# Four-layer graph network: where the inverse roots of the layernorms are computed, and who normalises the first one

## The chip, the cores and the metric

The kernel runs on all 8 cores of one Trainium2 chip. Every core executes the same program on its own 8 of the 64 graphs; the cores don't talk to each other. The metric is the device time in microseconds (us) of the slowest core. Engines are called PE (TensorE), DVE (VectorE), ACT (ScalarE), POOL (GpSimd) and SP (SyncE, which here only issues DMAs).

## The reference

The input `x` is 64 graphs x 128 nodes x 128 features, and one 128x128 adjacency matrix `adj` serves all graphs. Four layers follow each other, each with a residual and a layernorm without learned weights:

```
def _layernorm(x, axis=-1, eps=1e-05):
    return (x - mean(x)) / sqrt(var(x) + eps)

x = _layernorm(x + L0(x))   # graph attention over 256 edges, 4 heads
x = _layernorm(x + L1(x))   # two relu(adj @ x @ W + b) steps, then LSTM sweeps over windows of 1, 2, 3 and 4 nodes
x = _layernorm(x + L2(x))   # two graph convolutions with relu, (x + h) / 2
x = _layernorm(x + L3(x))   # softmax attention of the nodes, masked by adj and causal
```

All of it is in fp32. What matters here is `1 / sqrt(var + eps)`: one number for each node of each graph, 128 partitions x 4 values for a group of four graphs.

## The kernel before

A core's 8 graphs are two groups (`g` = 0, 1) of four (`GRP`), and a group's activations are one tile of 128 partitions x 512 floats: `x1` after the first layernorm, `x2`, `x3` after the next two. PSUM is used as eight banks of 128x512, four for each group (`bank(g, k)`). Each engine has its own list of instructions, written out by hand in the order in which they run; semaphores are the only link between lists. An engine that waits holds up all that is queued behind the wait. There is no planner.

**Layernorm** `j` (0 to 3) of group `g`: DVE takes `bn_stats` of four 128x128 tiles and `bn_aggr` of each (`moments_of`, L1018 and L1021), then an inverse root is computed, then four `tensor_scalar` instructions subtract the mean and multiply by `rstd` (L1039), one for each graph. PE starts on a graph's tile when it is written.

The inverse root has two forms. For `j` = 0 and 1, DVE adds epsilon (`var_eps`, L1026) and POOL raises to the power -0.5 (L377). For `j` = 2 and 3, ACT takes a square root (`root_of`, L862) and DVE a reciprocal (L1031). In the last layernorm DVE also makes `shift` = -mean * rstd (L1163), and ACT normalises six of the eight result tiles with `Identity(scale * x + shift)` (L870), DVE two (L1168).

**Table sets.** ACT evaluates its functions from a table set that has to be loaded; the loads are placed by hand. Before: natural_log at the start (for one Ln of `adj`, L743), exp_and_others ahead of the attention softmax of the first layer (L778), which also holds Tanh for the LSTM, sqrt_and_others (L884), exp_and_others again (L888), sqrt_and_others again (L893). Copy, Relu and Identity are in every set that is used.

**From the first layernorm to the LSTM.** PE issues nine matmuls on a constant tile that keep it busy (`keep_warm`, L420), then two bias products (L562), then `ax1 = adj @ x1` for both groups (L408, one wait for each x1 tile, each group followed by one product at L568), `h1` (L408), `ah1` (L408), `h2` (L579). ACT copies each group of `ax1`, `h1` (with Relu) and `ah1` out of PSUM (L795), and writes `h_all` with Relu (L803). LSTM: PE products L589, ACT gates with Tanh L810 and L819, DVE cell arithmetic.

**After the LSTM.** Second layernorm, read from PSUM; `new_x2(1)` waits for POOL. Then ACT and DVE share the copies: `keep_x2T` and `three_x2` on ACT, `keep_ax2` on DVE. Third layernorm out of `u_s`. PE then transposes `x3`, makes queries (L675), scores (L680), and so on to the result. ACT's list there is: load sqrt set, root(2,0), keep_x3T(0), root(2,1), load exp set, keep_queries(0) (`q`), exponentials, keep_pT(0), load sqrt set, keep_pT(1), root(3,0), result(0), root(3,1), result(1).

Of the kernel before, what the change touches and what calls it, by code (L numbers as in the profile page):

```python
# [25 lines left out]
P = 128  # L26
GRP = 4
# [5 lines left out]
WARM_UP = 12  # L33
KEEP_WARM = 9
STRIP = 32
# [10 lines left out]
def build(nc, B, E, HEADS, SKIPS, xt, xn, idx, w_q, early, late, lstm_w, lbias, row_bias, const, out):  # L46
# [16 lines left out]
    with ctx:  # L63
        def sb(name, shape, dt=F32):
            return ctx.enter_context(nc.sbuf_tensor(name, shape, dt))
# [8 lines left out]
        def sb_early(name, shape, dt=F32):  # L74
# [97 lines left out]
            for n, at in zip(later, places + [None] * len(later))]  # L172
# [6 lines left out]
        moments = sb("moments", [P, 4, G, GRP, 2])  # L179
        var_eps = sb("var_eps", [P, 4, G, GRP])  # L180
        mhalf = sb("mhalf", [P, GRP])
        rstd = sb("rstd", [P, 4, G, GRP])
        root = sb("root", [P, 2, G, GRP])
        shift = sb("shift", [P, G, GRP])


        names = ("warm_ok s_idx s_wq s_early s_late s_x0 s_rows s_const s_lb swide_ok rbhi_ok u_ok x2w_ok pn_ok "
                 "ident_ok ones_ok iota_ok mask_ok heads_ok own_dve own_pool var_ok rstd_ok perm_ok onehot_ok "
                 "row_ok sorted_ok ends_ok src_ok logadj_ok log_mm logrow_ok picked_ok one_mm one_ok reset_ok apad_ok q_mm qhi_ok qlo_ok "
                 "z_mm z_ok l_ok v_mm vhi_ok v_ok logit_mm diff_ok exp_ok ext_mm ext_ok total_mm vd_mm wv_ok y_mm y_ok r1_mm "  # L190
                 "x1_ok ax1_mm ax1_ok h1_mm h1_ok ah1_mm ah1_ok h2_mm h2_ok rs_mm rs_ok rsrows_ok w3_mm w3_ok "
                 "bias_ok half_ok lws_ok even3_ok even4_ok l_gate l_ig l_f l_cell l_tanh l_h r2_mm x2_ok x2T_mm x2T_ok ax2_mm ax2_ok "
# [7 lines left out]
        def bank(g, k):  # L200
            return ps[:, 4 * g + k, :]
# [8 lines left out]
        def by_batch(ap):  # L210
            return ap.rearrange("p (b n) -> p b n", b=GRP)
# [14 lines left out]
        def batches(g):  # L226
            return slice(g * GRP, (g + 1) * GRP)
# [90 lines left out]
        def _(pool):  # L318
# [54 lines left out]

            def inverse_roots(j):
                for g in range(G):
                    pool.wait_ge(S["var_ok"], G * j + g + 1)
                    nc.gpsimd.tensor_tensor(rstd[:, j, g, :], var_eps[:, j, g, :], mhalf[:],  # L377
                                            ALU.pow).then_inc(S["rstd_ok"], 1)

            def spread_even_nodes(g):  # L380
# [11 lines left out]

            inverse_roots(0)
            for g in range(G):
                spread_even_nodes(g)
            inverse_roots(1)


        @block.tensor
        def _(pe):  # L400
            mm = nc.tensor.matmul

            def project(dst, src_s, w, start=True, ready=None, g=0):
# [162 lines left out]
            for g in range(G):  # L566
                project(bank(g, 2), x1[:, g, :], adjT, ready="x1_ok", g=g).then_inc(S["ax1_mm"], 1)
                mm(bank(g, 1), rb_rows[:, 1, :], per_group_row(rs_plain[:]), start=True, stop=False,  # L568
                   skip_group_check=True)
            for g in range(G):  # L570
                pe.wait_ge(S["ax1_ok"], g + 1)
                project(bank(g, 3), ax1[:, g, :], wg0, start=False).then_inc(S["h1_mm"], 1)
# [44 lines left out]
            for k, g in UNITS:  # L617
                p, s = STEPS[k][:2]
                before = 0 if p == 1 else nth(k - s - 1, g)
                if p == 1:  # L620
                    pe.wait_ge(S["h2_ok"], g + 1)
# [115 lines left out]
        def _(act):  # L737
# [4 lines left out]

            nc.scalar.preload_act_table_set("natural_log")  # L743
            act.wait_ge(S["ones_ok"], 1)
# [56 lines left out]
            for g in range(G):  # L801
# [56 lines left out]

            def root_of(j, g):

                act.wait_ge(S["mv_ok"], G * (j - 2) + g + 1)
                activation(root[:, j - 2, g, :], moments[:, j, g, :, 1], ACT.Sqrt,  # L862
                           bias=ln_eps[:, j - 2:j - 1]).then_inc(S["root_ok"], 1)

            load_set = nc.scalar.preload_act_table_set

            def result(g):
# [7 lines left out]

            keep_x2T(0)
            three_x2(0)
            relu_h1(0)
# [16 lines left out]
            root_of(3, 0)  # L895
            result(0)
            root_of(3, 1)
            result(1)
# [3 lines left out]
        def _(dve):  # L902
# [112 lines left out]
            def moments_of(j, g, src):  # L1015

                for b in range(GRP):
                    m = v.bn_stats(stats[:, j, g, b, :], src(b))  # L1018
                done(m)
                for b in range(GRP):  # L1020
                    m = v.bn_aggr(moments[:, j, g, b, :], stats[:, j, g, b, :])  # L1021
                if j >= 2:
                    m.then_inc(S["mv_ok"], 1)
                    return
                done(m)
                v.tensor_scalar(var_eps[:, j, g, :], moments[:, j, g, :, 1], LN_EPS, None,  # L1026
                                ALU.add).then_inc(S["var_ok"], 1)

            def inverse_root(j, g):
                dve.wait_ge(S["root_ok"], G * (j - 2) + g + 1)  # L1030
                done(v.reciprocal(rstd[:, j, g, :], root[:, j - 2, g, :]))  # L1031

            def normalise(j, g, src, dst, ok):
                if j < 2:
                    dve.wait_ge(S["rstd_ok"], G * j + g + 1)
                else:
                    inverse_root(j, g)
                for b in range(GRP):
                    v.tensor_scalar(tile(dst, b), src(b), moments[:, j, g, b, 0:1], rstd[:, j, g, b:b + 1],  # L1039
                                    ALU.subtract, ALU.mult).then_inc(S[ok], 1)  # L1040

            def layernorms(j, at, ready, dst, ok):

                for g in range(G):
                    dve.wait_ge(S[ready], g + 1)
                    moments_of(j, g, tiles(at(g)))
                for g in range(G):
                    normalise(j, g, tiles(at(g)), dst[:, g, :], ok)

            layernorms(0, lambda g: bank(g, 1), "r1_mm", x1, "x1_ok")  # L1050

# [48 lines left out]
            for unit in UNITS:  # L1100
                new_cell(*unit)
                new_h(*unit)
                if unit == UNITS[-2]:
                    dve.wait_ge(S["r2_mm"], 1)
                    moments_of(1, 0, tiles(bank(0, 2)))

            def moments_when(j, g, src, ready):
# [34 lines left out]

            def new_x2(g):
                normalise(1, g, tiles(bank(g, 2)), x2[:, g, :], "x2_ok")

            def new_x3(g):
                normalise(2, g, tiles(u_s[:, g, :]), x3[:, g, :], "x3_ok")

# [11 lines left out]
            def shift_for_result(g):  # L1160

                inverse_root(3, g)
                v.scalar_tensor_tensor(out=shift[:, g, :], in0=moments[:, 3, g, :, 0], scalar=-1.0,  # L1163
                                       in1=rstd[:, 3, g, :], op0=ALU.mult, op1=ALU.mult).then_inc(S["shift_ok"], 1)

# [97 lines left out]
```

## Time and profile before

| | us |
|---|---|
| time, median of 3 runs (119.84 to 120.08) | 119.93 |
| the profiled execution's own time | 120.21 |
| its span on the slowest core (cores: 117.3 to 118.3) | 118.3 |
| PE busy | 107.4 (91%) |
| DVE busy | 69.8 (59%) |
| ACT busy | 66.7 (56%) |
| POOL busy | 16.6 (14%) |
| chain that ended last, by engine | PE 58%, DVE 24%, ACT 12%, issue 2% |

The span runs from the first to the last instruction of one core; the execution's own time holds in addition what lies around it (here 1.9 us). "Busy" is time in which an engine executes. The chain that ended last is the run of instructions, followed back from the last one, each of which was released by the one before; only time on it moves the end. In the timeline a row gives the start, the duration, the engine, the line, the operation, what it writes and reads, how often it ran, and in brackets how long the engine had been idle before it and who released it.

### The profile page before, as it was taken

To read this page: it belongs to the slowest core of one execution; us is meant where nothing else is said; L and a number is where in the kernel's file an instruction comes from. 1 tells how busy PE (TensorE), PEld (TensorE's weight loads), DVE (VectorE), ACT (ScalarE), POOL (GpSimd) and SP (SyncE) were. 2 spreads that over 40 slices of the span, in tenths; PEclk is the share of its full clock that TensorE was granted. 3 is DMA by queue.
4 is the path that set the end of the run, shared out by engine and by line. 5 is a ranking of instruction groups with operands and counts; after the bars stand their busy time and mean duration, and the time that the engine had idled before them with its cause. 6 is when DMAs were issued, how large, how long until landed. Compare 5 with 4: busy or idle time off the path is not lost.

```text
span 118.3 us, 1823 instructions; the slowest of 8 cores (117.3 to 118.3 us)
## 1 busy us (share of the span) xinstructions
PE 107.4 (91%) x647; PEld 82.9 (70%) x647; DVE 69.8 (59%) x245; ACT 66.7 (56%) x166; POOL 16.6 (14%) x42
## 2 busy tenths in 40 slices
PE   6999989999899998999899989998899997999910
PEld 2398767795795456889899979986847853585700
DVE  0853984999900155263767475567972088679670
ACT  4047975040266797566768767864335363657671
POOL 6945400003300036100000000003030000000000
PEclk9999999999999999999999999999999999999996
DMA  4799970000000000000000000000000000000013
GB/s 80 181 313 301 326 252 0 0 3 0 0 6 0 0 3 0 0 0 0 0 6 0 0 0 0 0 6 0 3 0 0 0 0 0 0 6 0 0 51 126
DMA packets 2312, 4.91 MB, mean 42 GB/s; under 512 B 512, under 2 KB 896, under 8 KB 2304
## 3 DMA queue, kind: packets, MB, share of 16 engines
q1 hardware_dynamic: 2016, 4.74, 13.0%
q8 instruction: 5, 0.08, 0.3%
q10 hardware_dynamic: 288, 0.07, 0.3%
q14 instruction: 3, 0.02, 0.1%
HBM read 4.28 MB, written 0.52 MB: 41 GB/s over the span
## 4 chain that ended last, share of the span: by engine, by line
PE 58%; DVE 24%; ACT 12%; issue 2%; ACTq 0%; DVEq 0%
PE ps L589 20%; PE ps L408 10%; PE ps L420 4%; DVE stats L1018 4%; ACT gate_t L810 4%; DVE wv L983 2%; PE ps L700 2%; DVE moments L1021 2%; PE ps L467 2%; PE ps L680 2%; ACT tanh_c L819 2%; PE ps L429 2%; PE ps L611 2%; PE ps L651 2%; PE ps L579 2%
## 5 line engine op out<-in xcount | busy, mean ns | idle before, releaser
L810 ACT ACTIVATE gate_t<-ps,gate_bias 128x128 f32<-128x128 f32 (+3 forms) x72 | 25.3, 421 | 5.0 <-PE ps L589 4.5
L589 PE MATMUL ps<-hid,lw 128*128 128x128 f32 (+2 forms) x96 | 15.2, 307 | 0.5 <-DVE hid L1076 0.4
L589 PEld LDWEIGHTS ps<-hid,lw 128*128 128x128 f32 x96 | 13.4, 191 | 1.5 <-DVE hid L1076 1.1
L589 PE MATMUL ps<-h_all,lw 128*128 128x256 f32 (+1 forms) x40 | 11.9, 450 | 0.0
L377 POOL TENSOR_TENSOR rstd<-var_eps,mhalf 128x4 f32<-128x4 f32 x4 | 4.1, 1016 | 52.4 <-DVE var_eps L1026 52.4
L589 PEld LDWEIGHTS ps<-h_all,lw 128*128 128x128 f32 x40 | 7.5, 188 | 4.5 <-issue 3.3
L819 ACT ACTIVATE tanh_c<-gate_t 128x128 f32<-128x128 f32 (+2 forms) x18 | 6.2, 344 | 7.1 <-DVE gate_t L1066 6.2
L1058 DVE SCALAR_TENSOR_TENSOR gate_t<-gate_t 128x512 f32<-128x512 f32 (+3 forms) x8 | 3.7, 457 | 10.3 <-ACT gate_t L810 10.3
L420 PE MATMUL ps<-warm 128*128 128x512 bf16 x23 | 8.0, 511 | 1.1 <-DVE warm L912 1.1
L589 PE MATMUL ps<-h_quads,lw 128*128 128x128 f32 x60 | 7.9, 278 | 0.5 <-DVE h_quads L1076 0.5
L589 PEld LDWEIGHTS ps<-h_quads,lw 128*128 128x128 f32 x60 | 7.2, 192 | 0.9 <-DVE h_quads L1076 0.9
L589 PE MATMUL ps<-h_thirds,lw 128*128 128x168 f32 x44 | 7.2, 311 | 0.3 <-DVE h_thirds L1076 0.3
L1061 DVE SCALAR_TENSOR_TENSOR input_gated<-gate_t 128x128 f32<-128x128 f32 (+2 forms) x12 | 3.9, 326 | 5.6 <-ACT gate_t L810 5.6
L589 PEld LDWEIGHTS ps<-h_thirds,lw 128*128 128x128 f32 x44 | 6.7, 188 | 0.7 <-issue 0.6
L1076 DVE SCALAR_TENSOR_TENSOR hid<-gate_t,tanh_c 128x128 f32<-128x128 f32 (+2 forms) x12 | 3.9, 328 | 4.9 <-ACT tanh_c L819 4.9
L420 PEld LDWEIGHTS ps<-warm 128*128 128x128 bf16 x23 | 2.7, 122 | 5.3 <-issue 3.3
L1018 DVE BATCH_NORM_STATS2 stats<-ps 128x6 f32<-128x128 f32 x24 | 5.3, 285 | 1.3 <-PE ps L700 0.9
L1039 DVE TENSOR_SCALAR x<-ps,moments,rstd 128x128 f32<-128x128 f32 x16 | 5.4, 403 | 0.4 <-POOL rstd L377 0.4
L408 PE MATMUL ps<-we,x 128*128 128x128 f32 x32 | 4.8, 292 | 0.3 <-DVE x L1039 0.3
L408 PEld LDWEIGHTS ps<-we,x 128*128 128x128 f32 x32 | 4.4, 192 | 0.9 <-DVE x L1039 0.8
L408 PEld LDWEIGHTS ps<-wl,h1T 128*128 128x128 f32 x32 | 4.0, 191 | 1.0 <-issue 1.0
L856 ACT ACTIVATE p<-ps,nmax 128x128 f32<-128x128 f32 x8 | 2.8, 365 | 3.3 <-DVE nmax L1128 3.3
(198 smaller groups left out, 208.4 us busy)
## 6 DMA issues: line engine op xcount, KB each, us to landing
lw<-lstm_w SPq DMA_DIRECT2D x3, 512.0 KB, 10.5
wl<-late SPq DMA_DIRECT2D x1, 704.0 KB, 9.8
xT<-xt SPq DMA_DIRECT2D x2, 256.0 KB, 4.6
x<-xn SPq DMA_DIRECT2D x1, 512.0 KB, 6.9
out<-o_s SPq DMA_DIRECT2D x2, 256.0 KB, 2.1
we<-early SPq DMA_DIRECT2D x1, 256.0 KB, 4.8
lw<-lstm_w SPq DMA_DIRECT2D x1, 256.0 KB, 7.2
rb<-row_bias SPq DMA_DIRECT2D x1, 192.0 KB, 5.9
```

The lines of the kernel that those rows point to most:

```text
L377: nc.gpsimd.tensor_tensor(rstd[:, j, g, :], var_eps[:, j, g, :], mhalf[:], ALU.pow).then_inc(S["rstd_ok"], 1)
L408: m = mm(tile(dst, b), tile(src_s, b), w, start=start, stop=True, skip_group_check=not start)
L420: mm(at, warm[:], per_group_row(warm[:]), start=True, stop=True)
L589: m = mm(gate_at(k, g, q), lw[:, mat, q, :], h, start=opens and opens_bank(k, q), stop=True, skip_group_check=True)
L810: m = activation(gate_out(k, g, q), gate_at(k, g, q), ACT.Tanh, scale=0.5 if p == 1 else 0.25, bias=gate_bias[:, p - 1, q:q + 1])
L819: activation(tanh_of(k, g), cell_of(k, g), ACT.Tanh, scale=0.5).then_inc(S["l_tanh"], 1)
L856: activation(tile(p3[:, g, :], b), tile(bank(g, 2), b), ACT.Exp, bias=nmax[:, r:r + 1], accum_out=rowsum[:, r:r + 1]).then_inc(S["p_ok"], 1)
L1018: m = v.bn_stats(stats[:, j, g, b, :], src(b))
L1039: v.tensor_scalar(tile(dst, b), src(b), moments[:, j, g, b, 0:1], rstd[:, j, g, b:b + 1], ALU.subtract, ALU.mult).then_inc(S[ok], 1)
L1058: v.scalar_tensor_tensor(out=cell, in0=i, scalar=1.0, in1=gg, op0=ALU.add, op1=ALU.mult).then_inc(S["l_cell"], 1)
L1061: v.scalar_tensor_tensor(out=input_gated[:, g, 0:w], in0=i, scalar=1.0, in1=gg, op0=ALU.add, op1=ALU.mult)
L1076: return v.scalar_tensor_tensor(out=out, in0=one, scalar=1.0, in1=other, op0=ALU.add, op1=ALU.mult)
```

## The change

- The inverse root is computed on ACT as `exp(-0.5 * ln(var + eps))`: two activations of 128x4 with a wait between them. This replaces POOL's power for `j` = 0 (both groups) and for `j` = 1, group 1, and ACT's square root with DVE's reciprocal for `j` = 2 and 3. Only (1, 0) stays with POOL.
- ACT's table sets are now natural_log at the start, natural_log_exp_and_others ahead of the first softmax (instead of exp_and_others), exp_and_others after `h_all` of group 0 and before the first LSTM gate, and natural_log_exp_and_others after the last LSTM tanh. The three later loads are gone.
- First layernorm: DVE normalises group 0 only. ACT normalises group 1 (`Identity` with scale and shift); DVE makes `x1_shift` between the second and third tile of group 0. DVE then copies `ax1` of group 0 out of PSUM, ACT that of group 1.
- `h_all` of group 1 is written by DVE (`max` with 0) instead of by ACT.
- `keep_warm` ahead of the first layernorm issues 6 matmuls instead of 9.

The core of the diff:

```
-KEEP_WARM = 9
+KEEP_WARM = 6
...
-            inverse_roots(0)
             for g in range(G):
                 spread_even_nodes(g)
-            inverse_roots(1)
+            pool.wait_ge(S["var_ok"], 1)
+            nc.gpsimd.tensor_tensor(rstd[:, 1, 0, :], var_eps[:], mhalf[:], ALU.pow).then_inc(S["powered_ok"], 1)
...
-            nc.scalar.preload_act_table_set("exp_and_others")
+            load_set("natural_log_exp_and_others")
...
             evacuate(y_s, 0, "y_mm", "y_ok")
-            evacuate(ax1, 2, "ax1_mm", "ax1_ok")
+            def inverse_root(j, g, n):
+                act.wait_ge(S["mv_ok"], G * j + g + 1)
+                activation(log_var[:, j, g, :], moments[:, j, g, :, 1], ACT.Ln,
+                           bias=ln_eps[:, 0:1] if j == 2 else ln_eps[:, 1:2]).then_inc(S["root_ok"], 1)
+                act.wait_ge(S["root_ok"], n)
+                activation(rstd[:, j, g, :], log_var[:, j, g, :], ACT.Exp, scale=-0.5).then_inc(S["rstd_ok"], 1)
+
+            inverse_root(0, 0, 1)
+            inverse_root(0, 1, 2)
+            act.wait_ge(S["x1shift_ok"], 1)
+            for b in range(GRP):
+                activation(tile(x1[:, 1, :], b), tile(bank(1, 1), b), ACT.Identity, bias=x1_shift[:, b:b + 1],
+                           scale=rstd[:, 0, 1, b:b + 1]).then_inc(S["x1s_ok"], 1)
+            act.wait_ge(S["ax1_mm"], 2)
+            copy(ax1[:, 1, :], bank(1, 2)).then_inc(S["ax1_ok"], 1)
             evacuate(h1, 3, "h1_mm", "h1_ok", ACT.Relu)
             evacuate(ah1, 0, "ah1_mm", "ah1_ok")
-            for g in range(G):
-                act.wait_ge(S["h2_mm"], g + 1)
-                activation(h_all[:, batches(g), :], by_batch(bank(g, 1)), ACT.Relu).then_inc(S["h2_ok"], 1)
+            act.wait_ge(S["h2_mm"], 1)
+            activation(h_all[:, batches(0), :], by_batch(bank(0, 1)), ACT.Relu).then_inc(S["h2_ok"], 1)
+            load_set("exp_and_others")
...
             for unit in UNITS:
                 gates(*unit)
                 squash(*unit)
+            load_set("natural_log_exp_and_others")
...
             keep_x2T(0)
+            inverse_root(1, 1, 3)
             three_x2(0)
...
             keep_n2(1)
-            load_set("sqrt_and_others")
-            root_of(2, 0)
+            inverse_root(2, 0, 4)
             keep_x3T(0)
-            root_of(2, 1)
-            load_set("exp_and_others")
+            inverse_root(2, 1, 5)
             keep_queries(0)
             exponentials(0)
             exponentials(1)
             keep_pT(0)
-            load_set("sqrt_and_others")
             keep_pT(1)
-            root_of(3, 0)
+            inverse_root(3, 0, 6)
             result(0)
-            root_of(3, 1)
+            inverse_root(3, 1, 7)
             result(1)
...
-            layernorms(0, lambda g: bank(g, 1), "r1_mm", x1, "x1_ok")
+            for g in range(G):
+                dve.wait_ge(S["r1_mm"], g + 1)
+                moments_of(0, g, tiles(bank(g, 1)))
+            dve.wait_ge(S["rstd_ok"], 1)
+            for b in range(GRP):
+                if b == 2:
+                    dve.wait_ge(S["rstd_ok"], 2)
+                    minus_mean(0, 1, x1_shift[:]).then_inc(S["x1shift_ok"], 1)
+                normalise_tile(0, 0, b, tiles(bank(0, 1)), x1[:, 0, :]).then_inc(S["x1_ok"], 1)
+            dve.wait_ge(S["ax1_mm"], 1)
+            v.tensor_copy(ax1[:, 0, :], bank(0, 2)).then_inc(S["ax1v_ok"], 1)
+            dve.wait_ge(S["h2_mm"], 2)
+            v.tensor_scalar(h_all[:, batches(1), :], by_batch(bank(1, 1)), 0.0, None, ALU.max).then_inc(S["h2v_ok"], 1)
```

## Rows read from the trace of the kernel before

**Rows 1.** The chain that ended last in order of time: start us, us, what.
```profile
29.71 0.32 DVE x L1039
...
100.50 1.28 ACT L888
```

**Rows 2.** Timeline, 15 to 36 us: the first layernorm; columns as explained above.
```profile
28.39 1.04 POOL L377 TENSOR_TENSOR rstd<-var_eps,mhalf 128x4 f32<-128x4 f32 x1 [14.82 <-DVE var_eps L1026]
...
28.93 0.82 PE L562 MATMUL ps<-rb_rows,rs_rows 128*128 128x512 f32 x2
29.13 0.38 DVE L1021 BATCH_NORM_AGGREGATE moments<-stats 128x2 f32<-128x6 f32 x4
29.54 0.17 DVE L1026 TENSOR_SCALAR var_eps<-moments 128x4 f32<-128x4 f32 x1
29.62 2.64 DVE L1039 TENSOR_SCALAR x<-ps,moments,rstd 128x128 f32<-128x128 f32 x8
...
31.56 0.60 ACT L795 ACTIVATE ax<-ps 128x512 f32<-128x512 f32 x1 [5.44 <-PE ps L408]
...
32.87 1.95 PE L408 MATMUL ps<-wl,ax 128*128 128x128 f32 x16
```

**Rows 3.** Timeline, 34 to 62 us: ACT from h_all to the first gates.
```profile
37.62 0.60 ACT L803 ACTIVATE h_all<-ps 128x512 f32<-128x512 f32 x1 [0.32 <-PE ps L579]
...
39.55 1.49 ACT L810 ACTIVATE gate_t<-ps,gate_bias 128x512 f32<-128x512 f32 x2 [0.45 <-PE ps L589]
...
41.21 0.69 ACT L810 ACTIVATE gate_t<-ps,gate_bias 128x512 f32<-128x512 f32 x1 [0.17 <-PE ps L589]
```

**Rows 4.** Groups of ACT by shape: count, busy us, mean ns, idle before.
```profile
L819 ACT ACTIVATE tanh_c<-gate_t 128x128 f32<-128x128 f32 x8 | 2.5, 309 | 3.0 <-DVE gate_t L1066 2.8
L819 ACT ACTIVATE gate_t<-gate_t 128x512 f32<-128x512 f32 x2 | 1.3, 630 | 0.1
L870 ACT ACTIVATE o_s<-ps,shift,rstd 128x128 f32<-128x128 f32 x6 | 2.3, 455 | 0.9 <-DVE shift L1163 0.9
```

**Rows 5.** Timeline, 76 to 86 and 84 to 119 us: second layernorm.
```profile
82.75 0.35 ACT L827 COPY w3T<-ps 128x256 f32<-128x256 f32 x1
...
85.08 0.60 ACT L831 ACTIVATE x2T<-ps 128x512 f32<-128x512 f32 x1 [1.98 <-PE ps L414]
85.34 0.38 DVE L1021 BATCH_NORM_AGGREGATE moments<-stats 128x2 f32<-128x6 f32 x4
85.98 0.69 DVE L1113 COPY ax<-ps 128x512 f32<-128x512 f32 x1
...
87.05 1.37 DVE L1039 TENSOR_SCALAR x<-ps,moments,rstd 128x128 f32<-128x128 f32 x4 [0.38 <-POOL rstd L377]
...
87.92 0.88 PE L414 MATMUL ps<-ident,x 128*128 128x128 f32 x4
...
88.63 1.06 PE L408 MATMUL ps<-we,x 128*128 128x128 f32 x8
```

**Rows 6.** Timeline, 84 to 119 us: third layernorm of group 1 to the first scores.
```profile
100.12 1.13 PE L675 MATMUL ps<-x3T,w3T 128*128 128x512 f32 x2 [0.69 <-ACT x3T L831]
100.19 0.30 ACT L862 ACTIVATE root<-moments,ln_eps 128x4 f32<-128x4 f32 x1
...
100.73 1.11 DVE L1039 TENSOR_SCALAR x<-u_s,moments,rstd 128x128 f32<-128x128 f32 x4
...
101.80 0.60 ACT L831 ACTIVATE q<-ps 128x512 f32<-128x512 f32 x1
...
102.45 1.16 PE L680 MATMUL ps<-x3T,q 128*128 128x128 f32 x8 [0.22 <-ACT q L831]
```

**Rows 7.** Timeline, 84 to 119 us: ACT around the third removed load.
```profile
109.25 1.28 ACT L893 ACT_TABLE_LOAD   x1
...
110.92 0.60 ACT L831 ACTIVATE pT<-ps 128x512 f32<-128x512 f32 x1 [0.39 <-PE ps L414]
```

**Rows 8.** Timeline, 0 to 15 and 76 to 86 us: PE's clock level and a pause.
```profile
1.11 5.30 PE L420 MATMUL ps<-warm 128*128 128x512 bf16 x12 [1.11 <-DVE warm L912]
...
83.22 1.16 PE L611 MATMUL ps<-half_ident,h_quads 128*128 128x128 f32 x8 [0.81 <-DVE h_quads L1076]
```

More of the change, by code:

```diff
@@ L179, in build @@
         moments = sb("moments", [P, 4, G, GRP, 2])
-        var_eps = sb("var_eps", [P, 4, G, GRP])
+        var_eps = sb("var_eps", [P, GRP])
         mhalf = sb("mhalf", [P, GRP])
         rstd = sb("rstd", [P, 4, G, GRP])
-        root = sb("root", [P, 2, G, GRP])
-        shift = sb("shift", [P, G, GRP])
+        log_var = sb("log_var", [P, 4, G, GRP])
+        shift = sb("shift", [P, 2, GRP])
+        x1_shift = sb("x1_shift", [P, GRP])
         names = ("warm_ok s_idx s_wq s_early s_late s_x0 s_rows s_const s_lb swide_ok rbhi_ok u_ok x2w_ok pn_ok "
-                 "ident_ok ones_ok iota_ok mask_ok heads_ok own_dve own_pool var_ok rstd_ok perm_ok onehot_ok "
+                 "ident_ok ones_ok iota_ok mask_ok heads_ok own_dve own_pool var_ok powered_ok x1s_ok x1shift_ok rstd_ok perm_ok onehot_ok "
                  "row_ok sorted_ok ends_ok src_ok logadj_ok log_mm logrow_ok picked_ok one_mm one_ok reset_ok apad_ok q_mm qhi_ok qlo_ok "
                  "z_mm z_ok l_ok v_mm vhi_ok v_ok logit_mm diff_ok exp_ok ext_mm ext_ok total_mm vd_mm wv_ok y_mm y_ok r1_mm "
-                 "x1_ok ax1_mm ax1_ok h1_mm h1_ok ah1_mm ah1_ok h2_mm h2_ok rs_mm rs_ok rsrows_ok w3_mm w3_ok "
+                 "x1_ok ax1_mm ax1_ok ax1v_ok h2v_ok h1_mm h1_ok ah1_mm ah1_ok h2_mm h2_ok rs_mm rs_ok rsrows_ok w3_mm w3_ok "
                  "bias_ok half_ok lws_ok even3_ok even4_ok l_gate l_ig l_f l_cell l_tanh l_h r2_mm x2_ok x2T_mm x2T_ok ax2_mm ax2_ok "
@@ L566, in _ @@
             for g in range(G):
-                project(bank(g, 2), x1[:, g, :], adjT, ready="x1_ok", g=g).then_inc(S["ax1_mm"], 1)
+                project(bank(g, 2), x1[:, g, :], adjT, ready=("x1_ok", "x1s_ok")[g]).then_inc(S["ax1_mm"], 1)
                 mm(bank(g, 1), rb_rows[:, 1, :], per_group_row(rs_plain[:]), start=True, stop=False,
                    skip_group_check=True)
-            for g in range(G):
-                pe.wait_ge(S["ax1_ok"], g + 1)
+            for g, ready in enumerate(("ax1v_ok", "ax1_ok")):
+                pe.wait_ge(S[ready], 1)
                 project(bank(g, 3), ax1[:, g, :], wg0, start=False).then_inc(S["h1_mm"], 1)
@@ L740, in _ @@
             act.dma_start(cst[:], const).then_inc(S["s_const"], 16)
-            nc.scalar.preload_act_table_set("natural_log")
+            load_set = nc.scalar.preload_act_table_set
+            load_set("natural_log")
             act.wait_ge(S["ones_ok"], 1)
@@ L857, in exponentials @@
                                accum_out=rowsum[:, r:r + 1]).then_inc(S["p_ok"], 1)
[L859 to L865, printed above, removed]
             def result(g):
@@ L1021, in moments_of @@
                     m = v.bn_aggr(moments[:, j, g, b, :], stats[:, j, g, b, :])
[L1022 to L1031, printed above, removed]
+                m.then_inc(S["mv_ok"], 1)
@@ L1033, in normalise, with normalise_tile @@
+            def normalise_tile(j, g, b, src, dst):
+                return v.tensor_scalar(tile(dst, b), src(b), moments[:, j, g, b, 0:1], rstd[:, j, g, b:b + 1],
+                                       ALU.subtract, ALU.mult)
             def normalise(j, g, src, dst, ok):
[L1034 to L1037, printed above, removed]
                 for b in range(GRP):
-                    v.tensor_scalar(tile(dst, b), src(b), moments[:, j, g, b, 0:1], rstd[:, j, g, b:b + 1],
-                                    ALU.subtract, ALU.mult).then_inc(S[ok], 1)
@@ L1042, in layernorms, with minus_mean @@
[L1042 to L1048, printed above, removed]
-            layernorms(0, lambda g: bank(g, 1), "r1_mm", x1, "x1_ok")
+                    normalise_tile(j, g, b, src, dst).then_inc(S[ok], 1)
+            def minus_mean(j, g, out):
+                return v.scalar_tensor_tensor(out=out, in0=moments[:, j, g, :, 0], scalar=-1.0, in1=rstd[:, j, g, :],
+                                              op0=ALU.mult, op1=ALU.mult)
@@ L1105, in _ @@
                     moments_of(1, 0, tiles(bank(0, 2)))
+                    dve.wait_ge(S["mv_ok"], G + 1)
+                    v.tensor_scalar(var_eps[:], moments[:, 1, 0, :, 1], LN_EPS, None, ALU.add).then_inc(S["var_ok"], 1)
             def moments_when(j, g, src, ready):
@@ L1143, in new_x2 @@
             def new_x2(g):
+                if g == 0:
+                    dve.wait_ge(S["powered_ok"], 1)
+                else:
+                    dve.wait_ge(S["rstd_ok"], 3)
                 normalise(1, g, tiles(bank(g, 2)), x2[:, g, :], "x2_ok")
             def new_x3(g):
+                dve.wait_ge(S["rstd_ok"], 4 + g)
                 normalise(2, g, tiles(u_s[:, g, :]), x3[:, g, :], "x3_ok")
@@ L1160, in shift_for_result @@
             def shift_for_result(g):
-                inverse_root(3, g)
-                v.scalar_tensor_tensor(out=shift[:, g, :], in0=moments[:, 3, g, :, 0], scalar=-1.0,
-                                       in1=rstd[:, 3, g, :], op0=ALU.mult, op1=ALU.mult).then_inc(S["shift_ok"], 1)
+                dve.wait_ge(S["rstd_ok"], 6 + g)
+                minus_mean(3, g, shift[:, g, :]).then_inc(S["shift_ok"], 1)
             def half_of_result(g):
```

7 lines of the change are left out of this document (1 added, 6 removed).

## The prediction

> **What bounds the kernel now.** I read the page's busy shares and its chain first: PE is busy most of the span and leads the chain, so time can be won only where the chain leaves PE or where PE waits. Then the chain in order of time, to find those places near the changed lines: the first layernorm, where DVE carries it alone until x1 is written, and the load L888, which stands on the chain with all of its 1.28 us [rows 1]. The timeline around each place then shows which instruction was waited for last. There are four places: the first layernorm [rows 2], the start of the LSTM [rows 3], the second layernorm of group 1 [rows 5], and the third of group 1 with ACT's list behind it [rows 6]. A fifth is the tail, where the two activations take the place of root and reciprocal. In between PE issues without a pause, and what is won ahead of such a stretch is kept through it.
>
> **Prices.** Ln with a bias column is the same form as the root: 0.30 us [rows 6]. An Exp of 128x4 without a bias column is not in the trace. The nearest form is the tanh without one: 309 ns for 128 elements and 630 ns for 512 [rows 4], so 0.84 ns an element, and 309 - 124 x 0.84 = 205 ns at four. I take 0.21; the upper bound is the root's 0.30, the lower the 0.17 of DVE's 128x4 instruction [rows 2]. The wait of ACT on its own semaphore is not shown either. A wait of DVE on its own semaphore costs 0.03 (aggr ends at 29.51, var_eps starts at 29.54 [rows 2]); I take 0.03, with 0 and 0.10 as ends. So mean-and-variance ready to rstd usable is 0.30 + 0.03 + 0.21 + 0.03 = 0.57 us. POOL's power took 1.04 alone [rows 2]. Root and reciprocal took 100.73 - 100.19 = 0.54 [rows 6].
>
> **First layernorm: -0.61.** The POOL result for group 0 was there at 28.39 + 1.04 = 29.43, but DVE reached x only at 29.62, behind its own queue [rows 2]. That queue loses two var_eps instructions. The first stood between group 0's moments and group 1's statistics, for some 0.16, so group 1's aggr runs from about 28.97 to 29.35 instead of 29.13 to 29.51. The second stood between aggr and x: var_eps started 0.08 ahead of x (29.54, 29.62), so instructions of DVE overlap by that much, and x can now start at 29.35 - 0.08 = 29.27. Its tiles follow at a pitch of (2.64 - 0.40) / 7 = 0.32 (0.40 being one tile). ACT starts Ln for group 1 at 29.38 and rstd is there at 29.95; DVE, whose second tile leaves the pipe just then, computes x1_shift (0.17) and goes on: the last tile of group 0 ends at about 30.77, was 29.62 + 3 x 0.32 + 0.40 = 30.98. ACT starts on group 1 at 30.15. Six such tiles took 455 ns each [rows 4], four in a row 1.50 us, so they end at 31.65; DVE's last ended at 29.62 + 2.64 = 32.26 [rows 2]. PE took up h1 at 32.87, 0.61 after that tile. With the same tail it takes it up at 31.65 + 0.61 = 32.26. The other thing h1 needs is ax1 of group 0: its copy could start at 31.56 [rows 2], now 0.21 earlier, and lasts 0.69 on DVE [rows 5] instead of 0.60, so it is there at 32.04, before it is needed. Bounds: -0.45 (Exp at 0.30, own wait at 0.10) to -0.7. From 32.87 PE issues sixteen and then more matmuls without a pause to the first LSTM gates, so 0.61 arrives there whole.
>
> **Fewer warm-up matmuls: 0.** They lie beside DVE's moments. Three at 0.21 less, PE is through with L562 at about 29.1 instead of 29.75 [rows 2] and waits for the first x tile, at 29.7. That is 0.6 to 0.9 us of pause (the end or the issue of L562), which replaces one of 0.33 to 0.5. The question is the clock, below.
>
> **Start of the LSTM: 0, just.** In the old times h_all of group 0 ended at 38.22 and the first gate began at 39.55 [rows 3]. With h_all of group 1 gone to DVE (idle there, with its next work behind the gates), a load of 1.28 fits from 38.22 to 39.51: 0.04 to spare. Behind that the second gate of the pair has about 0.17 and the third another 0.17 of idle before it [rows 3], so some 0.4 us of lateness would still not reach the chain.
>
> **End of the LSTM: 0.** The second new load starts where the copy of w3T started, 82.75, or 0.1 behind it; it ends at about 84.13, the copy at 84.48, and ACT was idle to 85.08 [rows 5]: cover 0.60. PE needs w3T only before group 1, near 87.
>
> **Second layernorm, group 1: -0.27.** Moments are ready at 85.72; ACT is through with x2T(0) at 85.68, so rstd is there at about 86.3. DVE first copies ax2 until 86.67 and then starts x2 there, not at 87.05 where POOL released it [rows 5]. That is 0.38 for DVE. PE's transposes began at 87.92 only because PE was busy, and the last waited for the last x tile (88.42); now the four run in 0.11 each, and L408 follows at 88.36 instead of 88.63 [rows 5]. three_x2(0) moves 0.6 later on ACT, in front of h1T, which starts at 87.9: covered. Bounds -0.1 to -0.38. PE then issues without a pause to the convolution's end.
>
> **Third layernorm and the attention: -0.32.** Group 0: 0.57 against 0.54 and a DVE that is busy anyway; 0. The load L884 stood in an idle ACT; 0. Group 1: x3 starts 0.03 later (100.76) and its last tile ends at 101.87. ACT's load of 1.28 between root and q is gone: the query product ends at 100.12 + 1.13 = 101.25, Exp at 100.73, so q starts at 101.28 instead of 101.80 and ends at 101.88 [rows 6]. The gain is not 0.52: next late are PE's transposes of x3(1), which stand before the scores in its list. The last starts at 101.91, and the scores some 0.2 later, at 102.13 instead of 102.45. The rest, a ping-pong of PE, DVE and ACT, shifts as it is. Bounds -0.2 to -0.45. The load L893 ended at 110.53 and ACT was idle for another 0.39 behind it [rows 7]; its removal is worth 0.
>
> **Tail: +0.06.** Two inverse roots on the chain, 0.03 each; 0.3 if Exp and own wait are at their upper ends.
>
> Sum: -0.61 - 0.27 - 0.32 + 0.06 = -1.14. Against the profiled execution's own 120.21 (span 118.3 plus 1.9 around it) that is 119.07. That execution is 0.28 above the median of the runs, so the forecast for the median is 119.93 - 1.14 = 118.8.
>
> A rule weighed: the load L888 began at 100.50, right behind the root's end at 100.49, and q began at 101.80, right behind the load's end [rows 1, 6]. So a switch of sets costs 1.28 here and nothing around it. The Trainium skill (ScalarE: Activation LUTs, What ACT_TABLE_LOAD costs) has each switch cost about 1.38 us of drain on top of the load's 1.28. By that rule the time would be the first rival's, below. The trace doesn't agree with it.
>
> **Rivals.**
> 1. *A new load costs more than its 1.28 where it now stands, so that it is the bound.* As a mechanism of this kernel: the loads stand directly before work that PE releases, with 0.4 us of cover (LSTM start) and 0.60 (LSTM end); it decides from there. If each were twice its length, the first would delay the third gate by 1.28 - 0.4 = 0.9 and the second x2T(0) by 0.68, of which some 0.6 reaches PE: -1.14 + 0.9 + 0.6 = +0.36, 120.3, slower. For it: the cover at the first gate is nominally 0.04. Against: three loads in the trace lie flush with their neighbours at 1.28 [rows 1, 7].
> 2. *PE falls to its lower clock in the pause before x1.* The row at the start shows the level: twelve matmuls of 512 columns in 5.30 us, 0.43 each, is 1.2 GHz, half of what the later rows show [rows 8]. If it fell there and came back after as long as at the start, PE's some 5 us up to the first gates would be doubled for most of it: +3.5 net of the gain, about 122.3. Against: a pause of 0.81 at 83.22 changed nothing, its eight matmuls taking 1.16 as elsewhere [rows 8].
> 3. *Less is kept: the joints bind.* Exp at 0.30 and ACT's own wait at 0.10 at each use, and ACT's tiles of x1 later by as much: -0.45 - 0.1 - 0.2 + 0.3 = -0.45, 119.5. For it: seven inverse roots with a wait in the middle, of which no row exists.
> 4. *The change gives nothing, as PE's total sets the time.* 119.9. Against: each of the three gains sits where the trace shows PE idle or waiting.
>
> **How the numbers follow.** Forecast 75% (118.4 to 119.2), rival 3 13%, rival 1 5%, rival 2 3%, rival 4 4%. The range 118.3 to 119.5 runs from the sum of the favourable bounds (-0.7 - 0.38 - 0.45 = -1.53, so 118.4, and 0.1 for the run's scatter) to rival 3. No change means within 0.2%, 0.24 us, about what a measurement of this kernel can tell. Faster 0.89 (forecast, rival 3 and a little of 4), same 0.05, slower 0.06.
>
> **What would show it.** x1 of group 1 written by ACT about 0.6 before the old 32.26, and h1 at about 32.26 against 32.87. The load after h_all ends before the first gate is ready, and gate 3 is released by PE. x2(1) starts right behind DVE's copy of ax2. The scores (L680) start some 0.3 closer to their x3 tiles, with no ACT release on them. All PE groups of L589 keep their mean durations. The prediction is wrong if the chain shows a load of ACT, or ACT's Exp waits beyond 0.6 us from the moments, or the matmuls after the pause take twice their time.

## The result and the profile after

The changed kernel takes 119.25 us (median of 15 runs, 119.07 to 119.93) against 120.16 us for the kernel before, timed beside it (15 runs). The ratio is 0.992, 95% interval [0.991, 0.994]: 0.9 us faster. Timed again later beside another pair it came out at 0.992 [0.989, 0.995]. The forecast was 118.8, from a median of 119.93 and a gain of 1.14; the gain was 0.9 by the runs and 1.08 by the two traces, taken from the first statistics of the first layernorm to the last result tile.

The page after: span of the profiled core, then busy us and share by engine, then the chain that ended last.

```profile
span 117.3 us, 1817 instructions; the slowest of 8 cores (116.0 to 117.3 us)
...
PE 105.9 (90%) x644; PEld 82.0 (70%) x644; DVE 68.7 (59%) x237; ACT 68.0 (58%) x177; POOL 14.0 (12%) x39
...
PE 56%; DVE 20%; ACT 13%; DMA 5%; issue 2%; SPq 1%; ACTq 0%; DVEq 0%
```

ACT took on 1.3 us of work and DVE gave up 1.1, but the shares say little: PE's is 90%, where it was 91%. The places have to be compared one by one. The first is the first layernorm, in the timeline of after (start us, duration, engine, line, what; in brackets the idle time before it and who ended it).

```profile
28.23 0.81 PE L557 MATMUL ps<-rb_rows,rs_rows 128*128 128x512 f32 x2
28.40 0.20 ACT L801 ACTIVATE rstd<-log_var 128x4 f32<-128x4 f32 x1
28.84 0.38 DVE L1024 BATCH_NORM_AGGREGATE moments<-stats 128x2 f32<-128x6 f32 x4
29.14 0.70 DVE L1028 TENSOR_SCALAR x<-ps,moments,rstd 128x128 f32<-128x128 f32 x2
29.25 0.30 ACT L798 ACTIVATE log_var<-moments,ln_eps 128x4 f32<-128x4 f32 x1 [0.65 <-DVE moments L1024]
29.57 1.60 PE L403 MATMUL ps<-we,x 128*128 128x128 f32 x8 [0.53 <-DVE x L1028]
29.58 0.20 ACT L801 ACTIVATE rstd<-log_var 128x4 f32<-128x4 f32 x1
29.82 0.16 DVE L1037 SCALAR_TENSOR_TENSOR x_shift<-moments,rstd 128x4 f32<-128x4 f32 x1
29.90 0.72 DVE L1028 TENSOR_SCALAR x<-ps,moments,rstd 128x128 f32<-128x128 f32 x2
30.02 1.51 ACT L807 ACTIVATE x<-ps,x_shift,rstd 128x128 f32<-128x128 f32 x4 [0.23 <-DVE x_shift L1037]
...
30.92 0.48 PE L563 MATMUL ps<-rs_plain,rb_rows 128*128 128x512 f32 x1
31.20 0.69 DVE L1050 COPY ax<-ps 128x512 f32<-128x512 f32 x1 [0.58 <-PE ps L403]
31.24 1.05 PE L403 MATMUL ps<-we,x 128*128 128x128 f32 x8
32.05 0.48 PE L563 MATMUL ps<-rs_plain,rb_rows 128*128 128x512 f32 x1
...
32.36 1.95 PE L403 MATMUL ps<-wl,ax 128*128 128x128 f32 x16
```

These rows answer to [rows 2]. x1 starts at 29.14, where it was 29.62, and h1 at 32.36, where it was 32.87. The group to look at is PE's eight products of group 1 at 31.24: they last 1.05, the length of eight products that wait for nothing, while those of group 0 at 29.57, which wait for tile after tile, last 1.60. ACT's tiles for group 1 began at 30.02 and were ahead of PE.

Then the start of the LSTM, which answers to [rows 3]:

```profile
37.11 0.60 ACT L814 ACTIVATE h_all<-ps 128x512 f32<-128x512 f32 x1 [0.32 <-PE ps L574]
37.73 1.28 ACT L815 ACT_TABLE_LOAD   x1
...
39.05 1.49 ACT L822 ACTIVATE gate_t<-ps,gate_bias 128x512 f32<-128x512 f32 x2
...
40.70 0.69 ACT L822 ACTIVATE gate_t<-ps,gate_bias 128x512 f32<-128x512 f32 x1 [0.17 <-PE ps L584]
```

The load ends at 39.01, the first gate starts at 39.05. The third gate still has its 0.17 of idle and PE as the releaser.

Second layernorm, for [rows 5]:

```profile
84.59 0.60 ACT L844 ACTIVATE x2T<-ps 128x512 f32<-128x512 f32 x1 [0.57 <-PE ps L409]
...
85.25 0.30 ACT L798 ACTIVATE log_var<-moments,ln_eps 128x4 f32<-128x4 f32 x1
...
85.48 0.69 DVE L1117 COPY ax<-ps 128x512 f32<-128x512 f32 x1 [0.27 <-PE ps L403]
85.58 0.20 ACT L801 ACTIVATE rstd<-log_var 128x4 f32<-128x4 f32 x1
...
86.09 1.36 DVE L1028 TENSOR_SCALAR x<-ps,moments,rstd 128x128 f32<-128x128 f32 x4
...
87.86 1.06 PE L403 MATMUL ps<-we,x 128*128 128x128 f32 x8
```

x2 of group 1 follows DVE's copy of ax2 with no wait on anyone. Third layernorm to the scores, for [rows 6], and the tail:

```profile
99.35 1.12 PE L670 MATMUL ps<-x3T,w3T 128*128 128x512 f32 x2 [0.69 <-ACT x3T L844]
99.65 0.21 ACT L801 ACTIVATE rstd<-log_var 128x4 f32<-128x4 f32 x1
...
100.51 0.60 ACT L844 ACTIVATE q<-ps 128x512 f32<-128x512 f32 x1 [0.66 <-PE ps L670]
101.22 1.09 PE L675 MATMUL ps<-x3T,q 128*128 128x128 f32 x8
101.43 0.69 DVE L1160 COPY x3T<-ps 128x512 f32<-128x512 f32 x1 [0.42 <-PE ps L409]
102.17 1.12 PE L670 MATMUL ps<-x3T,w3T 128*128 128x512 f32 x2
...
113.50 0.16 DVE L1037 SCALAR_TENSOR_TENSOR shift<-moments,rstd 128x4 f32<-128x4 f32 x1 [0.60 <-ACT rstd L801]
```

ACT's copy of the queries (q) is released by PE after 0.66 of idle; before, it stood behind the load.

**Where the time went.** All traces have the same landmarks, and a distance between two of them repeats to 0.02 us where nothing was changed. In us between starts, from the timelines:

| | stats of LN 1 → h1 | → first LSTM cell | → stats of LN 2 | → first u_s | → second row maximum | → last result tile |
|---|---|---|---|---|---|---|
| before | 6.06 | 8.20 | 39.17 | 14.90 | 11.31 | 8.39 |
| after | 5.61 | 8.20 | 39.20 | 14.60 | 10.92 | 8.42 |
| difference | -0.45 | 0 | +0.03 | -0.30 | -0.39 | +0.03 |

The sum is -1.08. What lies ahead of the first stretch (26.6 to 27.4 in the traces taken) and behind the last (3.3 to 3.7) varies from execution to execution, and the time counts the slowest core of eight, while a trace shows one. That is room enough for the runs' 0.9 beside the traces' 1.1; it is not shown to be the cause.

### The profile page after: what moved, and what is told of

Read it like the earlier page. It is cut to its first block, busy times and chain, and to the rows that moved or that the text cites. A ratio compares the mean times of both kernels' runs of the same rounds, so it can differ in the third digit from the quotient of the medians.

```text
span 117.3 us, 1817 instructions; the slowest of 8 cores (116.0 to 117.3 us)
## 1 busy us (share of the span) xinstructions
PE 105.9 (90%) x644; PEld 82.0 (70%) x644; DVE 68.7 (59%) x237; ACT 68.0 (58%) x177; POOL 14.0 (12%) x39
## 4 chain that ended last, share of the span: by engine, by line
PE 56%; DVE 20%; ACT 13%; DMA 5%; issue 2%; SPq 1%; ACTq 0%; DVEq 0%
PE ps L584 21%; PE ps L403 11%; DMA we<-early 5%; ACT gate_t L822 4%; DVE stats L1021 3%; DVE wv L986 2%; PE ps L462 2%; PE ps L409 2%; ACT tanh_c L831 2%; PE ps L670 2%; PE ps L606 2%; PE ps L675 2%; ACT o_s L875 2%; PE ps L646 2%; PE ps L574 2%
## 5 line engine op out<-in xcount | busy, mean ns | idle before, releaser
L415 PE MATMUL ps<-warm 128*128 128x512 bf16 x20 | 7.0, 513 | 1.1 <-DVE warm L915 1.1
L391 POOL TENSOR_TENSOR rstd<-var_eps,mhalf 128x4 f32<-128x4 f32 x1 | 1.2, 1206 | 34.1 <-DVE var_eps L1109 34.1
L798 ACT ACTIVATE log_var<-moments,ln_eps 128x4 f32<-128x4 f32 x7 | 2.1, 297 | 5.4 <-DVE moments L1024 5.3
L380 POOL COPY h_thirds<-h_all 128x168 f32<-128x168 f32 x2 | 1.2, 616 | 30.1 <-DVE h_all L1078 30.1
```

The lines of the kernel that those rows point to most:

```text
L415: mm(at, warm[:], per_group_row(warm[:]), start=True, stop=True)
```

## The experiments

All ratios are to the kernel before, timed on the same chip. The changed kernel's own is 0.9923 [0.9907, 0.9939].

**1. The division of the first layernorm taken back.** DVE normalises both groups, and ACT copies `ax1` of both out of PSUM; the roots stay on ACT.

```
-            dve.wait_ge(S["rstd_ok"], 1)
-            for b in range(GRP):
-                if b == 2: ... minus_mean(0, 1, x1_shift[:]) ...
-                normalise_tile(0, 0, b, ...)
+            for g in range(G):
+                dve.wait_ge(S["rstd_ok"], g + 1)
+                normalise(0, g, tiles(bank(g, 1)), x1[:, g, :], "x1_ok")
...
```

> The changed kernel, but DVE normalises both groups of the first layernorm and ACT copies ax1 of both. Theory A (what bounds h1 in the changed kernel is PE's own list: eight products of group 1 at 0.11 us behind group 0's, not ACT's tiles): DVE's eight x1 tiles start at 29.14 and end at 31.78, PE reaches h1 0.61 behind the last, at 32.39 against 32.36: the time stays within 0.1 us of the changed kernel, some 0.9 us under the kernel before. Theory B (the prediction's: the division itself is worth the earlier end of group 1's tiles): 0.2 us or more over the changed kernel.

Ratio 0.993 [0.992, 0.995], which can't be told from the changed kernel's. Its timeline:

```profile
29.26 2.61 DVE L1023 TENSOR_SCALAR x<-ps,moments,rstd 128x128 f32<-128x128 f32 x8
...
29.70 1.44 PE L403 MATMUL ps<-we,x 128*128 128x128 f32 x8 [0.53 <-DVE x L1023]
...
31.20 1.21 PE L403 MATMUL ps<-we,x 128*128 128x128 f32 x8
32.17 0.48 PE L563 MATMUL ps<-rs_plain,rb_rows 128*128 128x512 f32 x1
...
32.48 1.95 PE L403 MATMUL ps<-wl,ax 128*128 128x128 f32 x16
```

From the first statistics (26.87 here, 26.75 in the changed kernel) to h1 it is 5.61, exactly as with the division. Two effects of 0.16 cancel. Without the division PE's group 1 waits for tiles (1.21 for eight products, not 1.05). With it PE's group 0 is longer (1.60, not 1.44): `x1_shift` stands between DVE's second and third tile, and the third starts 0.76 behind the first (29.90 and 29.14), where the pitch of the eight tiles here gives 0.63. So the division in this order is worth nothing; no run places `x1_shift` elsewhere. The 0.45 comes from the other part: x1 starts 2.39 after the first statistics with or without the division, where it started 2.81 after them before [rows 2]. That is 0.42 of it; the last 0.03 is not assigned.

**2. One bias product left out between the groups.** The product at L563 for group 0 is not computed (that group lacks the bias of its second step).

```
-                mm(bank(g, 1), rb_rows[:, 1, :], per_group_row(rs_plain[:]), start=True, ...)
+                if g == 1:
+                    mm(bank(g, 1), rb_rows[:, 1, :], per_group_row(rs_plain[:]), start=True, ...)
...
-                mm(bank(g, 1), wg1, ah1[:, g, :], start=False, stop=True, ...)
+                mm(bank(g, 1), wg1, ah1[:, g, :], start=g == 0, stop=True, ...)
```

> The changed kernel without the bias product of h2 for group 0 (its part of the result lacks that bias), which takes 0.22 us of PE between the two groups' ax1 products. Theory A (PE's list bounds h1): h1 starts 0.22 us earlier. Theory B (ACT's last x1 tile, 31.53, bounds group 1's products): those end at 31.79 either way, so at most 0.0 to 0.05 earlier.

```profile
26.78 0.87 DVE L1022 BATCH_NORM_STATS2 stats<-ps 128x6 f32<-128x128 f32 x4
...
32.16 1.95 PE L403 MATMUL ps<-wl,ax 128*128 128x128 f32 x16
```

h1 starts 5.38 after the first statistics, 0.23 earlier: the product's own length. Ratio 0.989 [0.987, 0.991]. From the last tile of group 0 on, PE's list bounds h1, and ACT's tiles do not. Theory A stands.

**3. Both bias products moved into PE's pause.** They are issued before x1 is there, into bank 0; h2 stays in that bank, and ah1 moves to bank 1.

```
+            for g in range(G):
+                mm(bank(g, 0), rb_rows[:, 1, :], per_group_row(rs_plain[:]), start=True, stop=False, ...)
             for g in range(G):
                 project(bank(g, 2), x1[:, g, :], adjT, ...).then_inc(S["ax1_mm"], 1)
-                mm(bank(g, 1), rb_rows[:, 1, :], per_group_row(rs_plain[:]), start=True, stop=False, ...)
...
-                project(bank(g, 0), h1[:, g, :], adjT_plain)
+                project(bank(g, 1), h1[:, g, :], adjT_plain)
...
-                mm(bank(g, 1), wg1, ah1[:, g, :], start=False, stop=True, ...)
+                mm(bank(g, 0), wg1, ah1[:, g, :], start=False, stop=True, ...)
...
```

> The changed kernel with both bias products of h2 (0.22 us each) issued in PE's pause before x1 is there; for that h2 goes to bank 0 and ah1 to bank 1. Theory A: PE issues ax1 of both groups and then h1 without them, h1 at 31.93 instead of 32.36, bounded then by ax1 of group 0 (DVE's copy ends at 31.89): 0.4 us under the changed kernel, ratio to the kernel before about 0.989. Theory B also lets h1 come earlier, since one of the two products stands behind the last tile: 0.2 us.

```profile
28.97 0.63 PE L560 MATMUL ps<-rs_plain,rb_rows 128*128 128x512 f32 x2
...
29.68 2.50 PE L403 MATMUL ps<-we,x 128*128 128x128 f32 x16
...
31.32 0.69 DVE L1051 COPY ax<-ps 128x512 f32<-128x512 f32 x1 [0.58 <-PE ps L403]
32.06 2.05 PE L403 MATMUL ps<-wl,ax 128*128 128x128 f32 x16
```

h1 starts 0.41 earlier than in the changed kernel, but the first LSTM cell only 0.30 (5.20 and 8.31 in the table's columns). The reason is in the last two rows: DVE's copy of ax1 ends at 32.01, PE starts h1 0.05 behind it, and the sixteen products take 2.05 instead of 1.95. In this trace the first of them takes 377 ns and the others mostly 275, and its weight load starts with it at 32.06, where in the changed kernel the load ran ahead of the group (32.13 and 32.36). Eight products in a row likewise take 1.16 at 83.22, after a wait [rows 8], and 1.05 at 31.24 in the changed kernel, without one. Ratio 0.989 [0.988, 0.991]: faster than the kernel before, and 0.003 below the changed kernel's ratio. A second comparison put it beside the changed kernel:

> The changed kernel itself, beside the kernel with early bias products and on the same chip. From its trace: 1.08 us less than before between the first statistics and the last result tile, ratio to the kernel before 0.991. The first comparison gave 0.9923 [0.9907, 0.9939].

> The kernel with early bias products beside the changed kernel. Its trace has h1 0.41 us earlier and the first LSTM cell 0.30 us earlier, the rest unchanged to 0.02, so 0.30 us under the changed kernel, a ratio to the kernel before smaller by 0.0025. Rival: the scatter of what lies outside the compared stretch hides it and the ratio is the same within 0.001.

0.992 [0.989, 0.995] for the changed kernel, 0.990 [0.987, 0.992] with early bias products, 119.20 and 119.01 us. The intervals overlap, the difference of 0.002 to 0.003 is the same in both comparisons, and the traces give 0.30 us; I take it as real.

**4. The same, with DVE normalising both groups** (the edits of experiments 1 and 3 together).

> The kernel with early bias products, and with DVE normalising both groups. With the bias products out of the way PE is no longer the bound: the last x1 tile ends at 31.78 on DVE and PE reaches h1 0.26 behind it, at 32.05, against 31.93 with the division. So here the division is worth 0.1 us, and the time is 0.1 over the kernel with early bias products alone. Rival: the division is worth nothing here either (0), or the full 0.2.

5.38 and 8.21, so h1 comes 0.18 later than with early bias products and the division, and the first cell 0.08 later, near the 0.1 expected. By the runs the ratio is 0.993 [0.991, 0.996], which is 0.4 us over the kernel with early bias products and no better than the changed kernel; 0.08 us would not make that. The table's later columns agree to 0.02, so what the runs add to it stays open. Once PE's list is relieved the division is worth 0.08 us by the trace.

**5. Nine warm-up matmuls again.**

```
-KEEP_WARM = 6
+KEEP_WARM = 9
```

> The changed kernel with 9 instead of 6 warm-up matmuls ahead of the first layernorm. They end and L557 is issued before the first x1 tile is there (29.57), so theory A: no difference (within 0.1 us), and no change in the granted clock. Rival: the warm-up ran into PE's path, then 0.1 to 0.2 us over the changed kernel; or the clock needed them, then it is faster.

5.61 and 8.20 as with six; ratio 0.991 [0.990, 0.993]. It makes no difference in time, and the granted clock from 27 to 41 us is 1.00 in both.

**6. Logarithm and exponential for the last two layernorms alone**, in the kernel before, with one load behind the LSTM and none of the three later ones.

```
+            nc.scalar.preload_act_table_set("natural_log_exp_and_others")
...
-            load_set("sqrt_and_others")
             root_of(2, 0)
             keep_x3T(0)
             root_of(2, 1)
-            load_set("exp_and_others")
...
-                activation(root[...], moments[..., 1], ACT.Sqrt, ...)
+                activation(root[...], moments[..., 1], ACT.Ln, ...)
+                act.wait_ge(S["root_ok"], n)
+                activation(rstd[...], root[...], ACT.Exp, scale=-0.5)
...
```

> The kernel before with one part of the change alone: logarithm and exponential for the last two layernorms, with one load of natural_log_exp_and_others behind the LSTM and none of the three later ones; the first two layernorms stay with POOL. By the traces of before and after the attention part gives 0.40 us (after: scores, maxima and exponentials 0.40 earlier beyond what came in from the second layernorm) and the tail takes back 0.03: 0.37 us faster than before, ratio 0.997. The prediction's own term: 0.32 - 0.06 = 0.26. Rival (removed loads stood in idle time, the gain in the trace came from upstream): 0.

By its trace the stretch from u_s to the second maximum takes 10.91, against 11.31 before and 10.92 after: the whole of that column's gain comes from this part. The runs give 0.998 [0.995, 1.001], in line with 0.37 us and not clear of no change.

**7. The load put back in front of the queries.**

```
             inverse_root(2, 1, 5)
+            load_set("natural_log_exp_and_others")
             keep_queries(0)
```

> The changed kernel with a load of the set that is already there put back between the third layernorm's last inverse root and the copy of the queries. The load would run from 99.87 to 101.15, the copy from 101.17 instead of 100.51, and the scores from 101.82 instead of 101.22: 0.5 to 0.6 us over the changed kernel. Rival (the earlier queries are worth only what the transposes leave, as the prediction had it): 0.3. If a load of the set that is active costs nothing: 0.

```profile
99.99 1.28 ACT L893 ACT_TABLE_LOAD   x1
...
101.28 0.60 ACT L844 ACTIVATE q<-ps 128x512 f32<-128x512 f32 x1
...
101.93 1.16 PE L675 MATMUL ps<-x3T,q 128*128 128x128 f32 x8 [0.43 <-ACT q L844]
```

A load of the set that is already active takes its full 1.28, flush with its neighbours. The column is 11.45 instead of 10.92, +0.53; ratio 0.996 [0.994, 0.999], about 0.4 over the changed kernel. So the load had bound this place. Putting it back costs 0.14 more than the 0.39 that its removal gave, and the reason is where it stands: q starts 6.80 behind the first u_s here (94.48), 6.66 before (95.14 and 101.80). The load now waits for the logarithm and the exponential, where it stood right behind the root alone.

**8. The second layernorm's group 1 on POOL again.**

```
-            inverse_root(1, 1, 3)
...
+            v.tensor_scalar(var_eps2[:], moments[:, 1, 1, :, 1], LN_EPS, None, ALU.add).then_inc(S["var_ok"], 1)
...
+            nc.gpsimd.tensor_tensor(rstd[:, 1, 1, :], var_eps2[:], mhalf[:], ALU.pow).then_inc(S["powered_ok"], 1)
```

> The changed kernel, but the inverse root of the second layernorm's group 1 is POOL's again, with DVE's var_eps ahead of its copy of ax2. Expected: x2 of group 1 starts some 0.45 us later and PE's products behind it 0.26 us later: 0.26 us over the changed kernel. Rival (that gain is covered by PE's own work): 0.

```profile
87.23 1.37 DVE L1030 TENSOR_SCALAR x<-ps,moments,rstd 128x128 f32<-128x128 f32 x4 [0.38 <-POOL rstd L394]
...
88.82 1.06 PE L406 MATMUL ps<-we,x 128*128 128x128 f32 x8
```

The column to u_s takes 14.87 against 14.60, +0.27, and PE's projection of x2 starts 5.42 behind the products that add h for group 1, where it was 5.15 (before: 5.41). The trace decides; the runs (0.994 [0.991, 0.996]) can't tell 0.27 us.

**9. A second switch at each of the new loads**, in two kernels, one for each place. First ahead of the LSTM gates:

```
+            load_set("sqrt_and_others")
             load_set("exp_and_others")
```

> The changed kernel with a second set switch in front of the LSTM gates (sqrt_and_others, then exp_and_others). The load now there ends at 39.01, 0.04 before the first gate is released; another 1.28 delays the first gate by 1.24 and the third, the one on the chain, by about 0.8: 0.8 us over the changed kernel. If each switch costs a drain on top, 1.3 more per switch and over 2 us. Rival: ACT has slack later in the first sweep and 0.4 or less is seen.

```profile
37.69 1.28 ACT L815 ACT_TABLE_LOAD   x1
...
38.98 1.28 ACT L816 ACT_TABLE_LOAD   x1
40.27 1.84 ACT L823 ACTIVATE gate_t<-ps,gate_bias 128x512 f32<-128x512 f32 x3
41.57 0.69 DVE L1061 SCALAR_TENSOR_TENSOR gate_t<-gate_t 128x512 f32<-128x512 f32 x1 [2.91 <-ACT gate_t L823]
```

Two switches to another set in a row take 1.28 each with 0.01 between them: no further price shows. The first cell comes 1.04 later (9.24 against 8.20), the LSTM gives back 0.24 (38.96 against 39.20), and the ratio is 1.001 [0.999, 1.002], about 1.0 us over the changed kernel. The traces make it 1.04 - 0.24 = 0.80, the 0.8 expected, and the runs can't tell 0.8 from 1.0. The path to it was not the expected one: the first cell waits for the second gate, which ended at 40.54 and now ends 1.0 later, so that the cell has a cover of only 0.24. By the third DVE row of L1061 the delay, counted from h1, is 0.82. What the load can be late without the end of the LSTM noticing is thus 1.28 - 0.80 = 0.48.

Then behind the LSTM:

```
+            load_set("sqrt_and_others")
             load_set("natural_log_exp_and_others")
```

> The changed kernel with a second set switch behind the LSTM (sqrt_and_others, then natural_log_exp_and_others). The load there now ends at 83.63, the copy of w3T at 84.02, and ACT is idle for 0.57 before x2T(0). With one more, w3T ends at 85.28 and x2T(0) starts at 85.30 instead of 84.59; PE's products behind it come 0.45 to 0.5 later: 0.5 us over the changed kernel. Rival (more cover further on): under 0.2.

```profile
83.69 1.28 ACT L838 ACT_TABLE_LOAD   x1
...
85.25 0.60 ACT L845 ACTIVATE x2T<-ps 128x512 f32<-128x512 f32 x1
...
85.90 1.12 PE L644 MATMUL ps<-x2T,wl 128*128 128x512 f32 x2 [0.42 <-ACT x2T L845]
```

The column from the second layernorm's statistics to u_s is 15.09 against 14.60: +0.49, as expected. The ratio 0.998 [0.997, 1.000] is 0.7 us over the changed kernel, with an uncertainty of 0.3.

## Why the prediction was right, and where it was not

The direction and the range held, and so did the terms for the warm-up, for both ends of the LSTM and, to 0.03, for the second layernorm and the tail. The first layernorm failed in one step, and the attention part was mis-sized. The sum was 1.14 and the traces say 1.08, but the nearness is in part luck: the first layernorm gave 0.16 less than its term and the rest together 0.10 more. The 119.25 lies 0.45 above the forecast: 0.23 because the kernel before took 120.16 in 15 runs, where 3 runs had given 119.93, and 0.23 because the gain was 0.91 by the runs. So it lies just above the 118.4 to 119.2 that the forecast's 75% stood for, on the side of rival 3.

- *First layernorm, -0.61: measured -0.45, and the mechanism was wrong in part.* The first half held: DVE's list loses two var_eps and x1 starts 0.42 earlier relative to its statistics (forecast 0.35), and ACT's last tile ends at 31.53, 0.67 earlier relative to them than DVE's had (forecast 0.61). The step that failed is "With the same tail it takes it up at 31.65 + 0.61 = 32.26": the tail is now 32.36 - 31.53 = 0.83. The step took the distance from the last x1 tile to h1 over from before, where PE waited for the tiles (1.20 for the eight products of group 1), although with ACT's faster tiles PE no longer waits. From the last tile of group 0 (30.77 in the prediction's working) PE has two products to finish, then a bias product of 0.22, eight products at 0.11, and another bias product: this sum gives 32.4. Experiment 2 shows it: one bias product less gives 0.23, all of its length. Experiment 1 shows that the division, to which the step gave part of its gain, gives 0.
- *Fewer warm-up matmuls, 0:* right, by experiment 5. PE waited 0.53 before the first product and its weight loads 0.96 (forecast 0.6 to 0.9), and the matmuls behind kept their durations.
- *Start of the LSTM, 0:* right, with 0.04 to spare (39.01 to 39.05). The wider cover of 0.4 is 0.48 for the end of the LSTM, but 0.24 for the first cell, which hangs on the second gate and not on the third (experiment 9).
- *End of the LSTM, 0:* right; ACT was idle for 0.57 before x2T(0), forecast 0.60.
- *Second layernorm, -0.27:* -0.30 in the column; experiment 8 puts the root of group 1 at 0.27.
- *Attention, -0.32: measured -0.39.* The mechanism was right and the sizes were off. From ACT's first activation to x3 of group 0, credited with 0, it took 0.57, where root, u_s and reciprocal had made it 0.66; so x3 of group 1 starts 0.06 earlier relative to u_s, forecast 0.03 later. The scores start 0.21 behind its last tile, forecast 0.26, and so 0.45 earlier in all. Behind them the bound was not the transposes alone. This is the second query product before:

```profile
103.44 1.02 PE L675 MATMUL ps<-x3T,w3T 128*128 128x512 f32 x2
```

  Relative to u_s, PE now starts it 0.49 earlier, 0.05 behind DVE's copy of x3T(1) (101.43 + 0.69); it lasts 1.12 instead of 1.02, as after a wait, and 0.39 is left. The trace shows no idle PE there, so that the copy held it is inferred from these two numbers. Experiments 6 and 7 tie the place to the load.
- *Tail, +0.06:* +0.03. Exp on 128x4 took 0.205 us, forecast 0.21; ACT's wait on its own semaphore 0.03.
- *Rival 1* (new loads cost more): each took 1.28 with nothing around it. If the load were twice as long, the LSTM's start would lose 1.04 at the cell (0.8 after what the LSTM gives back; forecast 0.9) and its end 0.49 (forecast 0.6). The Trainium skill (ScalarE: Activation LUTs, What ACT_TABLE_LOAD costs) has a switch cost about 1283 ns for the load and about 1380 ns of drain on top. The traces agree with the load, 1283 ns each in the changed kernel, and not with the drain, as two loads in a row stand 0.01 apart (experiment 9).
- *Rival 2* (clock): in the 14 us around the pause the granted clock of the profiled core was 1.00, the level of 2.4 GHz. That column alone doesn't decide, as it reads 1.00 also from 1.1 to 6.4 us of the kernel before, where the twelve matmuls of [rows 8] took 0.44 each. The durations do: the sixteen products of h1 take 1.95 behind the pause, as before. Its 122.3 is 3.5 on top of the forecast's 118.8, not net of the gain as it says.
- *Rival 3* (less is kept): out as a mechanism, with Exp at 0.205 and ACT's own wait at 0.03. Its -0.45 for the first layernorm is what was measured, but from another cause. *Rival 4* (nothing is gained) is out by the three columns that shrink.

The runs' 0.9 against the traces' 1.08 leaves 0.2, within the scatter ahead of and behind the compared stretch. Its cause stays open.

## What to carry to other kernels

When a producer is made faster, don't carry over the distance from its last output to the consumer's next step: add up the consumer's own list from the point where it last really waited, and take the later of the two. A consumer that waits before its first input is a place to put its independent work, here two bias products worth 0.30 us by the traces. Splitting the producer over two engines gave nothing until they were moved, and 0.08 then. A table switch that stood where its engine was idle was free here, and in front of a copy that another engine waited for it cost what was left after the next wait, 0.4 of 1.28.

## What I had not expected of the hardware

- A load of the table set that is already active is not skipped: 1.28 us, as any other (experiment 7).
- A group of PE products that starts after a wait lasted 0.10 us longer than one issued without it (2.05 against 1.95 for sixteen, 1.12 against 1.02 for two of 512 columns). It is not only how the trace draws them: in experiment 3 the first cell came 0.11 later behind h1.
- POOL's power of 128x4 took 1.21 us in the changed kernel in the place where it took 1.01 before. In experiment 8 it took 1.20 there, and the next one 1.01. It was hidden, and its cause stays open.
